# A graph layer and a mixture of experts: preparation reordered, and beta added to the rows by GpSimd after they are read back

**Trace summary.** How to read it: one execution, slowest core, us unless ns; L and a number is a source line. 1 busy time by engine, 2 the same in 40 slices (tenths; PEclk the granted TensorE clock), 3 DMA queues, 4 the chain that set the end, 5 groups by cost and what they waited for, 6 DMA issues and landing times.

```text
span 1514.2 us, 23465 instructions
## 1 busy us (share of the span) xinstructions
PE 1254.8 (83%) x8385; PEld 999.1 (66%) x8385; DVE 964.8 (64%) x2268; ACT 492.3 (33%) x1083; POOL 725.3 (48%) x633
## 2 busy tenths in 40 slices
PE   0355445998599999989899899864999999999995
PEld 0244334897499998878788777752657657757754
DVE  4976389997377776766764168783347446436536
ACT  3355224232133333333334265541221231231220
POOL 1535958878777787777777102253012112112112
PEclk9677759999799999999999998875999999999998
DMA  7433459332333333333333293222020230231200
GB/s 211 157 123 107 135 149 284 90 85 73 99 91 89 102 87 92 92 92 95 88 95 98 80 375 117 95 96 88 7 96 15 97 102 17 96 100 45 82 0 9
DMA packets 99218, 153.32 MB, mean 101 GB/s; under 512 B 19770, under 2 KB 77236, under 8 KB 98723
## 3 DMA queue, kind: packets, MB, share of 16 engines
q1 hardware_dynamic: 70582, 82.42, 16.8%
q0 software_dynamic: 27056, 68.55, 15.6%
q10 hardware_dynamic: 1472, 0.96, 0.3%
HBM read 106.20 MB, written 49.13 MB: 103 GB/s over the span
## 4 chain that ended last, share of the span: by engine, by line
PE 49%; POOL 27%; issue 11%; DVE 7%; DMA 3%; ACT 1%; SPq 1%; DVEq 0%; POOLq 0%; ACTq 0%
POOL gath L770 24%; PE pH L1033 14%; PE pR L1046 13%; PE pR L884 4%; PE pR L885 4%; PE pR L965 3%; PE pT L822 2%; PE pG L985 2%; PE pH L869 1%; PE pT L869 1%; PE pR L969 1%; POOL sums L751 1%; PE pR L841 1%; DVE bn L1286 1%; SPq L513 1%
## 5 line engine op out<-in xcount | busy, mean ns | idle before, releaser
L770 POOL DMA_INDIRECT gath<-xn_table,stage x422 | 501.4, 1188 | 128.8 <-issue 127.3
L884 PE MATMUL pR<-res,rows 128*128 128x257 f16 x1372 | 313.8, 274 | 0.7 <-DVE sums L1485 0.7
L885 PE MATMUL pR<-res,rows 128*128 128x256 f16 x1372 | 313.8, 273 | 0.0
L808 POOL DMA_INDIRECT out_rows<-res,stage x64 | 71.1, 1110 | 397.6 <-DVE res L1708 317.9
L1434 DVE TENSOR_TENSOR rows<-key,rows 128x1568 f16<-128x1568 f16 (+1 forms) x260 | 249.3, 959 | 0.0
L1434 DVE TENSOR_TENSOR rows<-lane,rows 128x1024 f16<-128x1024 f16 (+1 forms) x260 | 177.2, 681 | 14.1 <-PE pT L869 10.8
L1154 ACT ACTIVATE rows<-pH 128x392 f16<-128x392 f32 x223 | 101.4, 495 | 251.6 <-PE pH L869 251.4
L1154 ACT ACTIVATE rows<-pT 128x392 f16<-128x392 f32 x224 | 102.1, 499 | 164.1 <-PE pT L869 164.0
L884 PEld LDWEIGHTS pR<-res,rows 128*128 128x128 f16 x1372 | 133.7, 97 | 16.9 <-issue 1.0
L885 PEld LDWEIGHTS pR<-res,rows 128*128 128x128 f16 x1372 | 134.2, 98 | 14.3
L1246 ACT ACTIVATE sums<-pH,b_now 128x465 f32<-128x465 f32 (+1 forms) x128 | 85.6, 669 | 152.8 <-PE pH L1033 152.8
(11 more groups left out here) (203 smaller groups left out, 1856.9 us busy)
## 6 DMA issues: line engine op xcount, KB each, us to landing
gath<-in_L_ffn_w SPq DMA_DIRECT2D x8, 1024.0 KB, 7.6
res<-in_L_ffn_w SPq DMA_DIRECT2D x8, 1024.0 KB, 7.4
slot_table<-fill SPq DMA_DIRECT2D x1, 7930.0 KB
stage<-slot_table SPq DMA_DIRECT2D x8, 910.0 KB
gath<-xn_table,stage POOLq DMA_INDIRECT x422
rows<-in_x SPq DMA_DIRECT2D x6, 1024.0 KB, 13.8
xn_table<-res SPq DMA_DIRECT2D x6, 1024.0 KB
res_table<-gath SPq DMA_DIRECT2D x12, 512.0 KB, 2.7
```

The source lines that it names most:

```text
L770: nc.gpsimd.indirect_dma_start(gath[:, (j % SLOTS) * COLS + k % COLS, 0:2 * D], None, xn_table, bass.IndirectOffsetOnAxis(ap=src_ix[:, k:k ...
L808: nc.gpsimd.indirect_dma_start(out, bass.IndirectOffsetOnAxis(ap=slot_rows[b][0:n, m, TOKEN:TOKEN + 1].bitcast(I32), axis=0), final[c][0:n ...
L884: nc.tensor.matmul(pD[:, 0:CNT], of, pieces[:, h, D:D + CNT], start=first, stop=False)
L885: done = nc.tensor.matmul(pD[:, 0:D], of, pieces[:, h, 0:D], start=False, stop=last)
```

**Starting point.**

| what | value |
|---|---|
| time, median of 3 runs | 1512.89 us (1512.22 to 1515.07) |
| profiled execution, its own time / its span | 1515.94 us / 1514.2 us |
| TensorE matmul, VectorE, ScalarE, GpSimd busy | 1254.8, 964.8, 492.3, 725.3 us |
| indirect gathers of the counting loop (L770) | 422, 1188 ns each, 501.4 us busy, 128.8 us idle before them, of which 127.3 us "issue" |
| first and last gather of the loop | 206.00 us, 836.93 us |
| mean granted TensorE clock | 0.92 |

**Task.**

```python
x = x + gnn(layernorm(x), edge_index)      # x: 6250 x 256, 200000 edges, sorted by dst
x = x + ffn(layernorm(x))

def gnn(x, edge_index, W_l, b_l, W_r, ln_gamma, ln_beta):
    src, dst = edge_index
    msg_sum = segment_sum(x[src], dst)
    deg = segment_sum(ones, dst)
    agg = msg_sum / maximum(deg, 1)[:, None]
    f = gelu(agg @ W_l.T + b_l + x @ W_r.T)
    f = (f - mean(f)) * rsqrt(var(f) + 1e-5) * ln_gamma + ln_beta
    return f + x

def ffn(x, gate_w, gate_b, w1, b1, w2, b2):   # 8 experts, capacity 1.25 * T / 8, top 1
    probs = softmax(x @ gate_w + gate_b)
    idx, prb = argmax(probs), max(probs)
    # each expert: relu(rows @ w1 + b1) @ w2 + b2, for the first C rows that chose it
    return where(kept, y * prb, 0)
```

**Modification.** GpSimd no longer adds beta to the rows in the preparation; it adds beta turn by turn when the rows have come back for the second product, and VectorE waits for that (`beta_added`) before it adds its result to the rows. Beta gets a buffer of its own, since its old place is overwritten by then. The stores of the rows no longer wait for GpSimd but for VectorE (`xs_ready`), and each is issued one group later in SyncE's order. The 17 reads of the chunks' edges go in four parts, each behind half a group's `b_l` add, instead of two. VectorE takes the statistics of group 1 ahead of the threshold search, and adds and statistics of groups 2 and 4 ahead of the order check. ScalarE spreads the chunk starts after group 2 instead of group 1 (`SPREAD_GROUP`), and SyncE's steps follow it.

```diff
+        beta_sb = sb("beta_sb", [P, D])
...
-        beta_sb = sums_flat[:, o + D:o + 2 * D]
-        o += 2 * D
+        o += D
...
-        SPREAD_GROUP = 1
+        SPREAD_GROUP = 2
         CLEARS = 7
-        CHUNK_READS = {3: range(0, PER // 2 + 1), 4: range(PER // 2 + 1, PER)}
+
+        CHUNK_READS = {(3, 0): range(0, 4), (3, 1): range(4, 9), (4, 0): range(9, 13), (4, 1): range(13, PER)}
+
+        ROWS_AFTER = {0: (0,), 1: (1,), 2: (2,), 3: (3,), 4: (4,), 5: (5,)}
...
             def store_rows(g):
                 t0, nt = GROUPS[g]
-                sp.wait_ge(r_biased, t0 + nt)
+                sp.wait_ge(xs_ready, g + 1)
                 sp.dma_start(rows_table[:, t0:t0 + nt, :], rows[:, t0:t0 + nt, 0:D]).then_inc(rows_spilled, 16)
 
             store_xn(0)
             store_res(0)
             store_rows(0)
-            store_xn(1)
-            store_res(1)
 
             sp.wait_ge(starts_found, 2)
             sp.dma_start(load_table.rearrange("(p r) -> p r", p=P), starts[:, 1, :]).then_inc(loads_stored, 16)
             sp.dma_start(start_table.rearrange("(p r) -> p r", p=P), starts[:, 0, :]).then_inc(starts_stored, 16)
-            store_rows(1)
+            store_res(1)
+            store_xn(1)
...
             for g in range(2, len(GROUPS)):
                 store_xn(g)
                 store_res(g)
-                if g == SPREAD_GROUP + 1:
+                if g == SPREAD_GROUP:
 
                     sp.wait_ge(chunk_row_made, len(RUNS))
                     sp.dma_start(chunk_table[2:3, :], chunk_row).then_inc(chunk_stored, 16)
                     sp.wait_ge(chunk_stored, 48)
                     sp.dma_start(chunk_in, chunk_table[2, :].rearrange("(p k) -> p k", p=P)).then_inc(chunk_in_in, 16)
-                store_rows(g)
-                if g == SPREAD_GROUP + 2:
-                    sp.wait_ge(ranges_found, 1)
-                    sp.dma_start(range_table.rearrange("(p n) w -> p n w", p=EP), ranges[:, :, :]).then_inc(ranges_stored, 16)
-                if g == SPREAD_GROUP + 3:
                     sp.wait_ge(starts_ready, 16)
                     for u in range(3):
                         gather_ixs(u, 0)
+                if g == SPREAD_GROUP + 1:
+                    sp.wait_ge(ranges_found, 1)
+                    sp.dma_start(range_table.rearrange("(p n) w -> p n w", p=EP), ranges[:, :, :]).then_inc(ranges_stored, 16)
+                for h in ROWS_AFTER[g - 1]:
+                    store_rows(h)
+            store_rows(len(GROUPS) - 1)
...
                     nc.gpsimd.tensor_tensor(v, v, b_l_sb[:, :].unsqueeze(1).to_broadcast([P, n, D]),
                                             ALU.add).then_inc(res_biased, n)
-                if g in CHUNK_READS:
-                    pool.wait_ge(code_stored, 16)
-                    pool.wait_ge(chunk_ix_made, 1)
-                    for k in CHUNK_READS[g]:
-                        nc.gpsimd.indirect_dma_start(
-                            chunk_edges[:, k, :], None, code_windows,
-                            bass.IndirectOffsetOnAxis(ap=chunk_ix[:, k:k + 1], axis=1)).then_inc(chunk_edges_in, 16)
-                pool.wait_ge(xs_ready, g + 1)
-                v = rows[:, t0:t0 + nt, 0:D]
-                nc.gpsimd.tensor_tensor(v, v, beta_sb[:, :].unsqueeze(1).to_broadcast([P, nt, D]),
-                                        ALU.add).then_inc(r_biased, nt)
+                    if (g, b) in CHUNK_READS:
+                        pool.wait_ge(code_stored, 16)
+                        pool.wait_ge(chunk_ix_made, 1)
+                        for k in CHUNK_READS[g, b]:
+                            nc.gpsimd.indirect_dma_start(
+                                chunk_edges[:, k, :], None, code_windows,
+                                bass.IndirectOffsetOnAxis(ap=chunk_ix[:, k:k + 1], axis=1)).then_inc(chunk_edges_in, 16)
...
             pool.wait_ge(tokens_set, 1)
+            for g, (t0, nt) in enumerate(TURNS):
+                pool.wait_ge(group_back[g], 32)
+                v = rows[:, t0:t0 + nt, 0:D]
+                nc.gpsimd.tensor_tensor(v, v, beta_sb[:, :].unsqueeze(1).to_broadcast([P, nt, D]),
+                                        ALU.add).then_inc(beta_added, 1)
             pool.wait_ge(table_filled, 32)
...
             stats(0)
+            stats(1)
             dve.wait_ge(pool_consts, THRESHOLDS_MADE)
...
             nc.vector.tensor_copy(row_ix[:, :], row_found[:, 1, :]).then_inc(rows_found, 1)
-            stats(1)
             add_xn(0)
...
                                     ).then_inc(starts_found, 1)
+            add_xn(2)
+            stats(4)
             check_order()
...
-            for g in range(2, len(GROUPS)):
+            for g in range(3, len(GROUPS)):
                 if g + 1 == len(GROUPS):
                     dve.wait_ge(pool_consts, POOL_CONSTS)
                     chunk_rows()
                 add_xn(g)
+                if g + 2 < len(GROUPS):
+                    stats(g + 2)
                 if g == SPREAD_GROUP + 1:
                     chunk_indices()
-                if g + 2 < len(GROUPS):
-                    stats(g + 2)
...
                 own.wait()
+                dve.wait_ge(beta_added, g + 1)
                 for j in range(nt):
                     own(nc.vector.scalar_tensor_tensor(rows[:, t0 + j, 0:D], stage[:, g % 2, j, 0:D], rs[:, j:j + 1],
                                                        rows[:, t0 + j, 0:D], ALU.mult, ALU.add))
```

More of the change, by code:

```diff
@@ L451, in gnn_moe @@
                              "xT_sb0", "r_ps0", "r_sb0"))
-        r_biased, res_biased, rows_spilled, b1T_ps, b1T_sb, keys_set, ones_set = (sem(s) for s in (
-            "r_biased", "res_biased", "rows_spilled", "b1T_ps", "b1T_sb", "keys_set", "ones_set"))
+        beta_added, res_biased, rows_spilled, b1T_ps, b1T_sb, keys_set, ones_set = (sem(s) for s in (
+            "beta_added", "res_biased", "rows_spilled", "b1T_ps", "b1T_sb", "keys_set", "ones_set"))
         res_spilled = [sem(f"res_spilled{b}") for b in range(2)]
```

**After the run.** Change in run time: -1.0%.

| | before | after |
|---|---|---|
| time, median of 4 runs | 1513.98 us (1512.22 to 1518.19) | 1499.79 us (1496.59 to 1500.44) |
| ratio, 95% interval | | 0.9897 (0.9875 to 0.9919) |
| profiled execution, its span | 1514.2 us | 1498.7 us |
| first gather of the counting loop | 206.00 us | 168.86 us |
| end of the loop (GpSimd's copy of the token numbers) | 863.07 us | 824.88 us |

The kernel is 1.0% faster; 1473 us were forecast. The preparation is 206.00 - 168.86 = 37.1 us shorter, and the loop hands that on whole: its end comes 38.2 us earlier. At the first slot index of the second product only 16.4 us of it are left, and these stay to the end of the span (15.5 us). So some 22 us were lost in one place: between the loop's end and the first slot index lie 74.0 us, where before the change there were 52.2 us.

What follows compares the result with a forecast made beforehand. GpSimd's gather stream was taken to pace the counting loop, behind a 206 us preparation held together by waits across engines. 1512.9 - 48 (earlier first gather) + 5 (stores) + 3 (second product) = 1473 us, between 1456 and 1493 us.

Steps and rivals of the forecast that it cites:

- an earlier first gather moves the counting loop as a whole: Counting loop: GpSimd's almost gapless gather stream paces it, so an earlier first gather moves everything behind it by as much.
- the preparation: Up to the first indirect gather, 206 us before: the first gather comes 48 us earlier, near 158 us.
- denser stores: Stores packed closer by the change may cost 5 us more.
- the time at which the chunk indices are found: Preparation: indices of the edge reads found near 108 us instead of 121 us, the reads right behind them, 36 us earlier.
- the second product: Its start gets 27.8 us of GpSimd adds; GpSimd is idle before its first scatter, only VectorE collisions count, 3 us.
- The way named for the other side: Denser stores hold the preparation at its old length, half the moved 27.8 us delays the second product: 1527 us; slower 0.03.

**Why the prediction was wrong.**

**The cause of the measured time, outright.** The change gains 37.1 us in the preparation and loses about 22 us in the second product (74.0 us from the end of the counting loop to the first slot index, 52.2 us before). GpSimd's beta adds there run in a row beside VectorE's first turn. A VectorE instruction with two inputs, or one with a scalar or a cast (TENSOR_SCALAR, CAST in the profile), that starts while such an add runs ends only when the add has ended: 4.54 us for a step of 0.16 us. The changed kernel took 0.9897 of the time before; with the adds left out it was 0.9789, and with the same adds on a buffer that nobody reads 0.9901, so the waiting comes from the instructions running side by side and not from the data.

**Right: an earlier first gather moves the counting loop as a whole.** The first gather came 37.1 us earlier and the end of the loop 38.2 us earlier.

**Right in kind, too large by 6 us: the preparation.** Forecast were 48 us, less 5 us for denser stores. Measured were 37.1 us. In the kernel with the new order alone the first gather was 16.8 us earlier, and taking the beta adds out brought the other 20.4 us; the first of VectorE's steps on the edges read, which took 13.03 us before the change, took 9.95 us with the adds still there and 1.29 us without them. The mis-sized term is the time at which the chunk indices are found, forecast near 108 us and measured at 116.6 us. From there to the first gather it took 168.86 - 116.6 = 52.2 us, about the 50 us that the forecast had. VectorE was busy for 86.29 of the 92.80 us up to the indices, and five of its steps from 71 us on were held up beside GpSimd's remaining `b_l` adds: 2.08 and 0.59 us for 0.17 us, 2.23 us for 0.17 us, 4.00 us for 2.29 us, 2.29 us for 0.15 us, together 8.2 us more. That is the size of the error, but it is read from the trace and no run took those adds away. With the statistics of group 1 behind the threshold search the indices came at 116.2 us, so the order of that part was not it. The order just ahead of the indices is a second candidate that no run tested: their input had landed by about 105 us (issued at 103.31 us, 1.7 us to landing), and VectorE reached them at 116.64 us, after the adds of one group and, moved ahead of them by the change, the statistics of another (106.21 to 116.52 us). Which of the two made the error stays open.

**Wrong: the second product, 3 us forecast and 22 us measured.** The step said that GpSimd is idle there until its first scatter, so only collisions with VectorE would count, and put a small number on these. GpSimd was idle, and only collisions counted, but they were the whole price. The adds were not laid on the timeline: they follow the rows as these come back and fill 28.6 us of the 35.3 us from 830.26 to 865.52 us, and VectorE's first turn falls into just that time. It took 866.60 - 838.90 = 27.7 us; without the adds the same turn took 843.72 - 835.68 = 8.0 us. That is 19.7 of the 22 us. Four groups of its steps carry the difference, 4.01 + 4.54 + 9.62 + 5.18 = 23.4 us against 0.17 + 0.16 + 1.67 + 1.67 = 3.7 us. TensorE and ScalarE then had nothing to do: TensorE did nothing from 854 to 866 us; the granted clock stood at 0.50 there, the lower of its two levels (1.2 of 2.4 GHz), and at 0.53 in the 12 us behind. What the clock added to the loss was not measured apart. The later turns were not disturbed, and the loss was never won back.

The price stood in the rows that the forecast quoted: a VectorE step of 1.28 us that lasted 13.03 us, from 180.78 us on, while two beta adds of about 4.5 us ran. It was used as a gain where the adds left and not as a cost where they arrived. The row was also read too simply, as between the two beta adds (L756) ran two `b_l` adds (L745), and the step waited for all four (GpSimd's timeline before):

```profile
179.08 4.53 POOL L756 TENSOR_TENSOR rows<-rows,sums 128x2048 f32<-128x2048 f32 x1
183.56 4.64 POOL L745 TENSOR_TENSOR gath<-gath,sums 128x1024 f32<-128x1024 f32 x2
188.16 4.49 POOL L756 TENSOR_TENSOR rows<-rows,sums 128x2048 f32<-128x2048 f32 x1
```

The Trainium skill has this as a rule: by "SBUF — State Buffer", sections "SBUF: two separate sides" and "Who interferes with whom", a VectorE instruction with two inputs in SBUF contends with a GpSimd instruction that reads SBUF, and whichever starts first keeps the shared ports for its whole length. With that rule the trace agrees: a step with two inputs that takes 0.16 us alone took 4.54 us and ended within 0.03 us of the add beside it, which had started first.

**The way named for the other side, a preparation held at its old length by denser stores and half of the moved adds delaying the second product, did not come as a whole.** The denser stores did not hold the preparation. But of the moved 27.8 us not half, nearly 22 us delayed the second product, which with 37 us gained still left a faster kernel.

**What would have kept the gain.** With each turn's add issued when VectorE has finished the turn before, so that most adds fall beside VectorE's statistics or into its waits for ScalarE, the complete kernel took 0.9785 of the time before, as fast as with no adds at all. Cutting the adds into 49 short ones gave 0.9831, with 62.6 us from the loop's end to the first slot index.

**What to carry to other kernels.**

Moving elementwise work to an idle GpSimd is not free: lay each of its instructions on VectorE's timeline, and count every VectorE instruction with two SBUF inputs, and every operation with a scalar, cast or copy, that falls beside one as waiting for its end. If the work must stay there, start it where VectorE is in steps that it does not hold up or waits for somebody else, and keep its instructions short. A row that shows a step held up beside an engine's work prices both ends of a move: the gain where that work leaves and the cost where it goes.

**What the runs showed of the hardware.**

- The length of the VectorE instruction did not matter: one on four columns, 0.16 us alone, took 4.54 us beside an add of 4.52 us, and 0.65 us beside adds of one tile.
- With GpSimd's adds in a row, VectorE got about one instruction in between two of them in the changed kernel: five instructions in the 12 us from 854 to 866 us. It can get none: before the change a step of 1.28 us waited through four adds and took 13.03 us.
- VectorE's batch statistics were not held up: eight took 2.71 us beside an add of 4.53 us, and 2.71 us with GpSimd idle. Nor was a reduction along the row: 1.82 us beside an add of 3.95 us in the kernel before, and 1.82 us in the changed kernel, where it ran with GpSimd idle.
- A cast of 128x8 was held up as the steps with two inputs are: 4.35 us in the kernel before and 2.23 us in the changed kernel, where one of that size beside no add took 0.17 us; each ended within 0.03 us of an add. A copy took 0.65 us for 0.17 us beside adds of one tile.
